# Half-chunk products of two blocks of the last graph layer placed in the row loop of the layer before

## The edit

Blocks 0 and 1 of the last layer's first stream leave the stream. Each is cut into 16 half chunks (2 tiles by 512 columns, 512 KB), 32 products in all: product n belongs to chunk n // 4, block n // 2 % 2 and half n % 2. From group 2 on, one product follows each row of the loop (24 in all). Products 24 to 27 run right after the loop and 28 to 31 behind chunk 6 of block 2, the first block left in the stream. They have two buffers of their own and two PSUM banks (2 and 3). To free the banks, the third layer's accumulator has one bank where it had two, and the two last tables are made one after the other in one bank, the second at the start of the next group. The order of the hooks that spread the scales and square the results is set anew for blocks 2 to 4. A semaphore of the first layer's statistics is merged with another, and the last block of the second layer gets its result from another bank.

```diff
+EARLY_ROW = 11
+        early = [Q[:, 2048:3072], Q[:, 3072:4096]]
-        def acc(b, off=0, w=BW):
-            return ps[:, bass.ds((b % 2) * BW + off, w)]
-        epi, epi2 = bank(2), bank(7)
+        def acc(L, b):
+            first = 4 if L == 3 and not (isinstance(b, int) and b < AHEAD) else 2
+            return ps[:, bass.ds((b % 2) * BW + first * BW, BW)]
+        acc2 = bank(0)
+        epi, epi2 = bank(1), bank(7)
-        turn = [bank(3, 2).rearrange("p (t i) -> p t i", i=P), bank(5, 2).rearrange("p (t i) -> p t i", i=P)]
+        turn = [bank(4, 2).rearrange("p (t i) -> p t i", i=P), bank(6, 2).rearrange("p (t i) -> p t i", i=P)]
...
# SyncE
+            def load_early(n):
+                c, b, h = n // 4, n // 2 % 2, n % 2
+                if n >= 2:
+                    sp.wait_ge(early_used, n - 1)
+                sp.dma_start(early[n % 2].rearrange("p (t i) -> p t i", t=2),
+                             adjT_v[:, CT * c + 2 * h:CT * c + 2 * h + 2, b * BW:(b + 1) * BW])\
+                    .then_inc(early_in[n % 2], 16)
...
                 load_row(r)
+                if r == EARLY_ROW:
+                    load_early(0)
+                if r >= EARLY_ROW:
+                    load_early(r - EARLY_ROW + 1)
             for c in range(NC):
                 sp.wait_ge(p_turned, 4 * (NT - RS + c // 2 + 1))
-                load_chunk(0, c)
-            with sp.Fori(1, NB) as b:
+                load_chunk(AHEAD, c)
+                if c % 2:
+                    load_early(NT - EARLY_ROW + c // 2 + 1)
+            for n in range(NT - EARLY_ROW + 5, 4 * NC):
+                load_early(n)
+            with sp.Fori(AHEAD + 1, NB) as b:
                 for c in range(NC):
-                    sp.wait_ge(used[3], b * NC + (c + 1 - NC))
+                    sp.wait_ge(used[3], b * NC + (c + 1 - NC * (AHEAD + 1)))
                     load_chunk(b, c)
...
# TensorE
-            def last_tables(b):
-                if b:
-                    pe.wait_ge(g4_st, b)
-                next_table(2, b, [(epi, W31[:, :]), (epi2, W32[:, :])])
+            def first_of_tables(b):
+                next_table(2, b, [(epi, W31[:, :])])
+            def second_of_tables(b):
+                pe.wait_ge(g_ok[2], b + 1)
+                next_table(2, b, [(epi, W32[:, :])])
+            def early_product(n):
+                c, b, h = n // 4, n // 2 % 2, n % 2
+                pe.wait_ge(early_in[n % 2], 16 * (n // 2 + 1))
+                pe.wait_ge(g_ok[2], c + 1)
+                for t in range(2):
+                    k = 2 * h + t
+                    mm = nc.tensor.matmul(acc(3, b), Gb[:, CT * c + k, :], early[h][:, t * BW:(t + 1) * BW],
+                                          start=c == 0 and k == 0, stop=c == NC - 1 and k == CT - 1)
+                mm.then_inc(early_used, 1)
+            def beside_weights(g, k):
+                if g >= 2:
+                    early_product(4 * (g - 2) + k)
+            pe.wait_ge(x_new[1], NB - 1)
             for g in range(NB):
                 turn_weights(g * BT)
+                if g > 1:
+                    second_of_tables(g - 2)
                 if g == 0:
                     turn_result1(NB - 1)
                 else:
                     half_block(g - 1, 1, 1)
+                beside_weights(g, 0)
                 turn_weights(g * BT + 1)
                 if g == 0:
                     pe.wait_ge(h_rows[1], NB)
                 else:
                     t1_attention(g - 1)
-                if g > 1:
-                    pe.wait_ge(acc_copied[2], g - 1)
+                if g:
+                    pe.wait_ge(acc_copied[2], g)
                 half_block(g, 0, 0)
+                beside_weights(g, 1)
                 turn_weights(g * BT + 2)
                 half_block(g, 0, 1)
                 if g:
                     turn_rows(2, g - 1)
+                beside_weights(g, 2)
                 turn_weights(g * BT + 3)
+                beside_weights(g, 3)
                 if g:
-                    last_tables(g - 1)
+                    first_of_tables(g - 1)
                 half_block(g, 1, 0)
             half_block(NB - 1, 1, 1)
...
-            stream(0, 3, Gb, slot, landed(0),
+            def tables_of_last():
+                next_table(2, NB - 1, [(epi, W31[:, :]), (epi2, W32[:, :])])
+            def early_end():
+                pe.wait_ge(g4_st, NB)
+                pe.wait_ge(l3_const, 4)
+                spread_d(0)
+                for n in range(4 * NC - 4, 4 * NC):
+                    early_product(n)
+            second_of_tables(NB - 2)
+            for n in range(4 * NC - 8, 4 * NC - 4):
+                early_product(n)
+            stream(2, 3, Gb, slot, landed(0),
                    {0: lambda: t1_attention(NB - 1), 3: lambda: turn_rows(2, NB - 1),
-                    5: lambda: last_tables(NB - 1)}, wait_table=lambda c: pe.wait_ge(g_ok[2], c + 1))
-            pe.wait_ge(g4_st, NB)
-            pe.wait_ge(l3_const, 4)
-            with pe.Fori(1, NB) as b:
+                    5: tables_of_last, 6: early_end, 7: lambda: squares(0)},
+                   wait_table=lambda c: pe.wait_ge(g_ok[2], c + 1))
+            stream(3, 3, Gb, slot, landed(0),
+                   {2: lambda: spread_d(1), 4: lambda: squares(1), 6: lambda: spread_d(2)})
+            pe.wait_ge(acc_copied[3], 3)
+            stream(4, 3, Gb, slot, landed(0),
+                   {0: lambda: squares(2), 2: lambda: spread_d(3), 5: lambda: squares(3)})
+            with pe.Fori(AHEAD + 3, NB) as b:
                 stream(b, 3, Gb, slot, landed(0),
                        {1: lambda: spread_d(b - 1), 4: lambda: squares(b - 1)})
...
# ScalarE
+            def second_table_out(b, src):
+                hold(act, (g_mm[2], min(2 * b + 2, 2 * NB - 1)))
+                nc.scalar.activation(hs_flat, src, ACT.Copy).then_inc(g4_st, 1)
...
                 copy_weights(r)
+                if g > 1 and s == 0:
+                    second_table_out(g - 2, epi)
```

More of the change, by code:

```diff
@@ L174, in bank, with result_of @@
             return ps[:, 512 * i:512 * (i + n)]
-        def acc(b, off=0, w=BW):
-            return ps[:, bass.ds((b % 2) * BW + off, w)]
-        epi, epi2 = bank(2), bank(7)
+        def acc(L, b):
[3 more added lines that the diff above has]
+        epi, epi2 = bank(1), bank(7)
         epi_k = epi.rearrange("p (k d) -> p k d", d=P)
-        turn = [bank(3, 2).rearrange("p (t i) -> p t i", i=P), bank(5, 2).rearrange("p (t i) -> p t i", i=P)]
+        turn = [bank(4, 2).rearrange("p (t i) -> p t i", i=P), bank(6, 2).rearrange("p (t i) -> p t i", i=P)]
         epi01 = bank(7)
+        epi_last1 = bank(3)
+        def result_of(L, b):
+            return epi if L >= 2 else epi_last1 if L == 1 and isinstance(b, int) and b == NB - 1 else epi01
         epi01_k = epi01.rearrange("p (k d) -> p k d", d=P)
@@ L226, in gnn_kernel @@
         consts = sem("consts")
+        early_in = [sem(f"early_in{u}") for u in range(2)]
         dconst = sem("dconst")
@@ L229, in gnn_kernel @@
         row_in = [sem(f"row_in{s}") for s in range(RS)]
-        s_bn, s_stat, s_rstd, s_pool = sem("s_bn"), sem("s_stat"), sem("s_rstd"), sem("s_pool")
+        s_stat, s_rstd, s_pool = sem("s_stat"), sem("s_rstd"), sem("s_pool")
         s_h, s_turned, s_ht, s_gmm, s_g = (sem(n) for n in ("s_h", "s_turned", "s_ht", "s_gmm", "s_g"))
@@ L271, in gnn_kernel @@
             sem(n) for n in ("zst_ok", "key_mm", "key_ok", "v8_ok", "i8_ok", "top_ok", "xb_ok"))
+        early_used = sem("early_used")
         d_ch, d_pool, s4_ok, d2_sum, d2_ok, g4s_ok, g4s_out = (
@@ L349, in _ @@
                 load_row(r)
+                if r == EARLY_ROW:
+                    load_early(0)
+                if r >= EARLY_ROW:
+                    load_early(r - EARLY_ROW + 1)
             for c in range(NC):
                 sp.wait_ge(p_turned, 4 * (NT - RS + c // 2 + 1))
-                load_chunk(0, c)
-            with sp.Fori(1, NB) as b:
+                load_chunk(AHEAD, c)
[4 more added lines that the diff above has]
+            with sp.Fori(AHEAD + 1, NB) as b:
                 for c in range(NC):
-                    sp.wait_ge(used[3], b * NC + (c + 1 - NC))
+                    sp.wait_ge(used[3], b * NC + (c + 1 - NC * (AHEAD + 1)))
                     load_chunk(b, c)
             for c in range(NC):
-                sp.wait_ge(used[3], NC * (NB - 1) + c + 1)
+                sp.wait_ge(used[3], NC * (NB - 1 - AHEAD) + c + 1)
                 load_chunk(0, c)
@@ L445, in stream @@
                     for k in range(CT):
-                        mm = nc.tensor.matmul(acc(b), G[:, CT * c + k, :], src(c, k),
+                        mm = nc.tensor.matmul(acc(L, b), G[:, CT * c + k, :], src(c, k),
                                               start=(c == 0 and k == 0),
@@ L453, in landed @@
             def landed(layers):
-                return lambda b, c: pe.wait_ge(chunk_in[c], b * 16 + 16 * (layers * NB + 1))
```

(64 more changed lines are left out.)

## What the kernel has to compute

```python
def _L2_gnn_ref(inlayer, inlayer2, adj_mat, W1, w2, b2, w3, b3):
    in_fts = jnp.einsum('ne,he->nh', inlayer2, W1)
    f1 = in_fts @ w2 + b2
    f2 = in_fts @ w3 + b3
    logits = adj_mat * (f1[:, None] + f2[None, :])
    bias_mat = -1000000000.0 * (1.0 - (adj_mat > 0).astype(jnp.float32))
    coefs = jax.nn.softmax(jax.nn.leaky_relu(logits, 0.01) + bias_mat, axis=1)
    return coefs @ inlayer

def _L3_gnn_ref(x, A, W1, b1, W2, b2, sigma, k):
    def _lap_mul(A, x):
        d = 1.0 / jnp.sqrt(jnp.sum(A, axis=-1))
        return d[:, None] * (A @ (d[:, None] * x))
    z = _lap_mul(A, x) @ W1 + b1
    z = jax.nn.leaky_relu(z, negative_slope=0.1)
    sq = jnp.sum(z * z, axis=-1)
    d2 = jnp.maximum(sq[:, None] + sq[None, :] - 2.0 * (z @ z.T), 0.0)
    S = jnp.exp(-jnp.sqrt(d2 + 1e-10) / (2.0 * sigma))
    ranks = jnp.argsort(jnp.argsort(-S, axis=-1), axis=-1)
    S = jnp.where(ranks < k, S, 0.0)
    return _lap_mul(S + A, x) @ W2 + b2

...
h = jnp.maximum(_layernorm(x, axis=-1), 0.0)
x = x + _L2_gnn_ref(h, L2_gnn_inlayer2, adj, ...)
h = jnp.maximum(_layernorm(x, axis=-1), 0.0)
x = x + _L3_gnn_ref(h, adj, ..., 1, 4)
```

## Baseline

| | |
|---|---|
| time, median of 3 runs | 1828.97 us (1826.57 to 1829.82) |
| the profiled execution's own time | 1830.24 us |
| its span | 1828.5 us |
| busy TensorE / VectorE / ScalarE / GpSimd | 1667.7 / 1308.7 / 1015.4 / 316.5 us |
| granted TensorE clock, mean | 0.964 |

### Profiler output for the unedited kernel

The page is one execution under the profiler, slowest core; times in us unless marked ns, Lnnn a source line. Parts: engine busy times, 40 slices in busy tenths (PEclk is TensorE's granted clock), DMA queues, the critical chain, the costliest instruction groups (busy, mean ns, idle before and its releaser), DMA issues.

```text
span 1828.5 us, 16487 instructions
## 1 busy us (share of the span) xinstructions
PE 1667.7 (91%) x5732; PEld 949.9 (52%) x5732; DVE 1308.7 (72%) x1255; ACT 1015.4 (56%) x818; POOL 316.5 (17%) x241
## 2 busy tenths in 40 slices
PE   5979999999885688888888899999899999999998
PEld 3634444444332577777777754444344444444443
DVE  4798887788878999999999602212289999963331
ACT  2598888887999888888988710000044544500000
POOL 1000000000223111212112112000001010157770
PEclk9989999999998898899998999999899999999999
DMA  9788888887562333344333469888600000099994
GB/s 327 239 293 299 278 279 287 277 285 278 181 204 95 130 147 144 144 146 183 144 144 144 147 217 319 276 281 276 196 0 0 12 0 11 11 305 356 362 366 138
DMA packets 158571, 362.09 MB, mean 198 GB/s; under 512 B 8481, under 2 KB 17569, under 8 KB 154289
## 3 DMA queue, kind: packets, MB, share of 16 engines
q1 hardware_dynamic: 112466, 276.86, 44.0%
q10 hardware_dynamic: 40176, 69.74, 11.5%
q0 software_dynamic: 5872, 14.75, 2.5%
HBM read 355.01 MB, written 6.31 MB: 198 GB/s over the span
## 4 chain that ended last, share of the span: by engine, by line
PE 56%; DVE 22%; issue 12%; ACT 8%; DMA 1%; POOL 1%; SPq 0%; DVEq 0%; ACTq 0%; POOLq 0%
PE ps L446 23%; PE ps L420 11%; PE ps L433 10%; DVE work L1180 7%; PE ps L559 3%; DVE adj_ring L1108 3%; DVE adj_ring L1105 3%; PE ps L551 3%; ACT adj_ring L795 3%; DVE work L1184 3%; ACT work_small L791 1%; DVE work L1049 1%; ACT work L805 1%; ACT work L791 1%; PE ps L478 1%
## 5 line engine op out<-in xcount | busy, mean ns | idle before, releaser
L637 PE MATMUL ps<-work 128*128 128x512 f32 x512 | 264.2, 598 | 4.7 <-ACT work L866 4.7
L420 PE MATMUL ps<-adj_ring,table_a 128*128 128x512 f32 x512 | 231.5, 598 | 2.0 <-DVE table_a L980 1.0
L559 PE MATMUL ps<-work,table_a 128*128 128x256 f32 x1024 | 229.6, 383 | 2.9 <-ACT table_a L713 2.9
L551 PE MATMUL ps<-ident,adj_ring 128*128 128x128 f32 x1024 | 148.1, 306 | 89.2 <-ACT adj_ring L795 53.2
L446 PE MATMUL ps<-adj_ring,table_b 128*128 128x512 f32 x512 | 223.5, 593 | 1.6 <-POOL work L1303 1.6
L446 PE MATMUL ps<-adj_ring,table_a 128*128 128x512 f32 x512 | 221.3, 592 | 1.1 <-ACT table_a L887 1.1
L433 PE MATMUL ps<-work,table_b 128*128 128x512 f32 x432 | 201.2, 614 | 12.6 <-ACT work L755 12.6
L559 PEld LDWEIGHTS ps<-work,table_a 128*128 128x128 f32 x1024 | 194.8, 193 | 28.9 <-ACT table_a L713 3.1
L551 PEld LDWEIGHTS ps<-ident,adj_ring 128*128 128x128 f32 x1024 | 132.3, 158 | 105.0 <-ACT adj_ring L795 56.8
L1273 POOL TENSOR_TENSOR small<-small,columns 128x4 f32<-128x4 f32 x16 | 57.8, 3614 | 639.2 <-DVE small L1000 639.2
L446 PEld LDWEIGHTS ps<-adj_ring,table_a 128*128 128x128 f32 x512 | 96.7, 190 | 120.4 <-issue 120.4
(11 more groups left out here) (168 smaller groups left out, 2151.9 us busy)
## 6 DMA issues: line engine op xcount, KB each, us to landing
adj_ring<-in_adjT SPq DMA_DIRECT2D x192, 1024.0 KB, 6.4
adj_ring<-in_adjT ACTq DMA_DIRECT2D x64, 1024.0 KB, 5.6
adj_ring<-in_adj SPq DMA_DIRECT2D x32, 2048.0 KB, 7.6
work<-in_inlT SPq DMA_DIRECT2D x8, 512.0 KB, 12.4
x_feat<-in_x SPq DMA_DIRECT2D x4, 512.0 KB, 10.4
f_bc<-f_row SPq DMA_DIRECT2D x1, 2048.0 KB
table_plain<-h_stage POOLq DMA_DIRECT2D x8, 256.0 KB, 3.9
table_a<-table_plain POOLq DMA_DIRECT2D x1, 2048.0 KB, 15.8
```

What stands on the lines that cost most here:

```text
L420: mm = nc.tensor.matmul(bank(0), Ga[:, CT * c + k, :], A[:, n % STREAMS, k * BW:(k + 1) * BW], start=False, stop=c == NC - 1 and k == CT - 1)
L551: mm = nc.tensor.transpose(turn[q % 2][:, t, :], row_of(r)[:, j * P:(j + 1) * P], ident[:, :])
L559: mm = nc.tensor.matmul(acc(g, h * 256, 256), Ga[:, j, :], src[:, j - NT // 2 * part, :], start=j == 0, stop=j == NT - 1)
L637: nc.tensor.matmul(bank(j), z_st[u], zT[:, j * BW:(j + 1) * BW], start=True, stop=False)
```

## Forecast, written ahead of the run

VectorE was taken to pace the third layer's row loop and TensorE to be the path behind it. 42 us leaving that path, less 3, 6, 2, 4, 3 and 4, gave 20 us gained: 1809 us, range 1798 to 1822.

## Timing with the edit

The edit hardly moved the run time (-0.3%).

The changed kernel takes 1823.62 us (median, 1821.74 to 1824.67) against 1828.97 for the one before: a ratio of 0.997 with a 95% interval from 0.996 to 0.998. It is faster by 5.35 us, not by 20, and the time lies above the range.

The account below looks back on a forecast made before the run.

Parts of the forecast that it names:

- charged 22 us: All deductions from the 42 us that leave the path behind the loop: 3, 6, 2, 4, 3 and 4 us.
- charged 9 us: Third layer's row loop: 3 us for lag where the clock is below full, and 6 us in the last four rows.
- 3 us for lag: Row loop: TensorE at 51.8 of 55 us stays under VectorE's 54.14; 3 us allowed where the clock is below full.
- 6 for the last group: Last four rows: VectorE runs out, TensorE and ScalarE take turns; 6 of the last 7 us of products charged.
- The rival that I named: Row loop: ScalarE waits fixed, 61 us in 55, 6 us lost in each of six groups, ending at 1840; slower given 0.04.
- charged 2 and 3 us: Behind the loop: products 26 and 27 load after 24 and 25 free buffers, 2 us; 30 and 31 wait for 28 and 29, 3 us.
- GpSimd's constants (charged 4 us: Behind the loop: closing products wait for GpSimd's constants one chunk earlier than before, when these came at about 1095; 4 us.
- Block 3's loads behind the half chunks (charged 4 us): Behind the loop: block 3's loads, queued on SyncE behind products 30 and 31, meet the table's load at full DMA; 4 us.

Follow-up runs that it names:

- the three edits together: Changed kernel with the fourth product ahead of the fourth row's turning, two more half-chunk buffers, and the constants ahead of the last norm: 1800.02 us, ratio 0.9837.

## Review

### Why the prediction was wrong

**The main cause.** 24 products of 1.72 us, 41 us, left the path behind the loop as forecast, but some 35 us came back, and 5.35 us were gained. The loop became 14.9 us longer (442.8 to 457.7), and from its end to the last chunk of the first streamed block TensorE spent 63.5 us on work that takes 42.2 without waits, 21.3 us lost, where the kernel before waited 1.6. That leaves 6.7 us of gain by these two lengths, and 5.35 were measured. With the fourth product of each group in a better place, two more load buffers and the constants made earlier, the kernel took 1800.0 us, and 1789.1 with GpSimd's bias addition cut to 1 of 32 tiles as well; so the loop and these waits were the missing gain. The forecast charged 22 us and the runs show 36: 5.9 too little for the loop, 9.4 for the loads of four half chunks and 2.8 for GpSimd's constants, and 4 too much for the loads of block 3.

**The loop (charged 9 us, measured 14.9).** The forecast charged 3 us for lag while VectorE sets the pace and 6 for the last group. The five groups 2 to 6 lost 11.9 us (286.2 to 298.1), and from the last group's first exponential to the loop's end it was 4.2; the part without products was 1.2 shorter. So the term of 3 us is the one that failed here. Its step compared sums: 44.84 us of TensorE's work and 7 of products in 55 us, still below VectorE's 54.14. But TensorE and ScalarE wait for each other by turns in a row: exponential, penalty, turning by quarters through two buffers, then the half block. What TensorE gets in addition lengthens the chain unless it stands where TensorE waits. Three of a group's four products stood in the chain, 5.2 us. Without them the chain would be some 53.8 us (an estimate, 59.0 less 5.2), and VectorE's pace gave 57.1 us a group before, so that 3.3 of the 5.2 us were free and a group took 59.0 (60.6 where the turning ran at the low clock). With the products and their loads left out the loop took 441.1 us, so banks and tables were not the cause; with one product of four moved into the wait for the exponential, and every load left in, it took 447.2, and 443.2 in two more kernels with that loop. Counted from the first exponential of group 2 alone, the loop took 352.6 us before, 368.7 in the changed kernel, 352.1 without the products, and 358.1, 358.5 and 358.5 with the one moved. The rival that I named, TensorE with its waits for ScalarE as the loop's pace, had this mechanism, and its size was wrong: it forecast 6 us a group, and groups lost 2.4 on the average. The waits for ScalarE are not fixed, they fell from 36.7 to 21.3 us in 220. Its end at 1840 us was also added up wrongly: beside the six groups the other charges are 13 us and not 17, which gives 1836.

**The loads of products 26, 27, 30 and 31 (charged 2 and 3 us, measured 4.6 and 9.8).** This is the charge that was furthest off. That each is issued only when the product two ahead has freed its buffer was right. The size failed in two ways: TensorE idled 8.1 us for these loads where 5 were charged, and the rest, some 6 us, is work at the lower clock. The longer of the two waits, 5.4 us, was for loads that moved beside the 2 MB load of the table; that this load is what made it longer was not tested alone. With two more buffers both waits went and the time fell to 1807.6 us, 16 below the changed kernel.

**GpSimd's constants (charged 4 us, measured 5.6 of waiting, 1.2 of slow clock).** The mechanism was right. Taking the wait away alone gave only 6 us (1817.3), because the wait for the load behind it then grew, from 8.1 us to 12.6 with the one for the first pair; most of what was gained is slow clock.

**The slow clock was left out of the sum behind the loop.** Over the 25 us from 1116 the granted clock was 0.73, where the kernel before had 1.00 over the whole stretch from 1063 to 1140. After an idle time of 5.6 us the eight matmuls that spread the scales took 2.05 us instead of 0.89, and the eight records of products 30 and 31 took 6.65 instead of 3.4 after 5.4 us of idling: the engine was on the lower of its two levels, 1.2 GHz. Of the 21 us, 13.7 were waits and about 7.5 the clock. By the Trainium skill, "TensorE: Matmul & The Clock Gate", the part on the HAM clock gate, the array's clock is set by how busy the engine has been recently; these rows agree.

**Block 3's loads behind the half chunks (charged 4 us).** No such wait came: from 1150 to 1200 TensorE is busy 50.00 of 50 us, with DMA at 0.91, and from 1141 to 1300 it waits for no load.

### What to carry to other kernels

Before work is put into an engine's idle time, read the chain of waits of that loop, not the sums: only idle time that the added piece can fill without moving the next handover is free, and its place in the program decides (moving one product of 1.72 us from behind the turning to beside an exponential took a group from 59.0 to 57.2 us). Price a new wait on TensorE with the slow clock that follows it, here 7.5 us on 13.7. Give loads for moved work their buffers and issue place ahead of the last free moment, and look at what else the same stretch loads; a wait taken away alone may only uncover the next.

### What the runs showed of the hardware

VectorE's scalar_tensor_tensor with both inputs in SBUF (128x512) took 9.33 us beside a GpSimd addition of 8.81 that began 0.02 us earlier, and 0.69 beside one of 1.00 us. In the kernel before the same step has 5.68 us, hidden there:

```profile
1102.39 8.83 POOL L1310 TENSOR_TENSOR x_feat<-x_feat,work_small 128x4096 f32<-128x4096 f32 x1 [4.83 <-DMA work_small<-in_b]
1106.10 5.68 DVE L1156 SCALAR_TENSOR_TENSOR work<-work 128x512 f32 x1 [0.91 <-ACT work L856]
```

The step's length is what is left of the addition and 0.5 to 0.6 us more: it began 3.7 us into the addition here and 0.02 us into it in the kernel with the three edits together, and ended 0.56 and 0.54 us behind the addition's end. In the changed kernel it began at 1129.96, took 3.57 us, and ended 0.55 behind the addition (1124.16, 8.82 us). Where the addition is of one tile, both begin at 1106.51 by the trace, the step takes 0.69 us and the addition 1.00; a tile is 8.81/32 = 0.28 us by the whole addition, so here, by this estimate, it was the addition that waited. The Trainium skill, "SBUF — State Buffer", section "SBUF: two separate sides", says that VectorE with two SBUF inputs and a GpSimd operation that reads SBUF share a port pair under an exclusive lock, held for the whole instruction by whichever starts first; these rows agree.

A half chunk of 512 KB takes 3.6 us from issue to landing at the least, and took 11.5 in the kernel with the constants made earlier, with 2 MB on another queue and block 3's loads behind it. In that stretch the table's queue moved 2.16 MB and the matrix's 1.83. The Trainium skill, "DMA: Bandwidth & Descriptors", section "Issuing engines are not separate DMA queues", says that DMAs issued from different engines run on the same 16 DMA engines and interleave; that both queues moved bytes in this stretch agrees. Why this half chunk took longer than the two in the changed kernel beside the same table load (6.8 us by their median, 7.6 at most) is not settled; the share that block 3's loads behind it had was not measured apart.

A loop with the same instructions differed by 3 to 4 us between kernels (457.7, 457.7 and 461.1; 447.2, 443.2 and 443.2), so parts of the account are no sharper than that. In the second three the difference lies ahead of the first product (358.1, 358.5 and 358.5 from there on).
